# Two attention layers with an added matrix: the second layer mixed one row tile at a time, and bands copied inside SBUF

### What does this kernel compute?

```python
def layer(x, adj, wq, bq, wk, bk, wv, bv):          # x (2048, 256), adj (2048, 2048), all f32
    q, k, v = x @ wq.T + bq, x @ wk.T + bk, x @ wv.T + bv
    att = softmax(q @ k.T * 256 ** -0.5) + adj
    return relu(att @ v)

h = layer(x, adj, weights of layer 0) + (x @ wres.T + bres)
h = layer(h, adj, weights of layer 1) + h
out = layernorm(x + h)                              # no scale, no shift, eps 1e-5
```

### Which lines change?

In the second layer a tile's mixing stands alone. The turned attention of one tile is the weight (128x128 at rest) and v moves through with its 256 columns, so the result comes out row by feature: 48 matmuls of 256 columns per tile in place of 24 of 512. It follows three tiles behind the scores. The residual (x plus the first layer's result) is turned by TensorE ahead of it, copied by ScalarE into the rows, and each tile is added up, normalized and, by pairs, stored on its own. GpSimd makes all low parts of the second layer. VectorE turns tile n - 2, ahead of the division of tile n, where it turned tile n - 1 behind it. At the change of layers all values are made before the second queries. In both layers the bands go straight from partition to partition, 12 DMAs of 64 KB per tile on the SP queue, and the next tile of adj is loaded ahead of them; ScalarE still copies the own band.

```diff
+ROWS_LAG = 3
+ROWS_SLOTS = 3
 ...
             def spread(n):
                 if n >= SLOTS:
                     sp.wait_ge(tile_turned, (n - SLOTS + 1) * GROUP)
                 for i in range(CHUNKS):
                     sp.wait_ge(combined, n * CHUNKS + i + 1)
-                    for at in others(i):
-                        rows_at = slice(at.start * BAND, at.stop * BAND)
-                        sp.dma_start(scratch[n % SLOTS, i, rows_at], mix[rows_at, n % SLOTS, i * BANK:(i + 1) * BANK])\
-                            .then_inc(bounced[i], DMA)
-                for i in range(CHUNKS):
-                    sp.wait_ge(bounced[i], len(others(i)) * DMA * COPIED[n])
-                    for at in others(i):
-                        sp.dma_start(band(bands, i)[:, n % SLOTS, at],
-                                     scratch[n % SLOTS, i].rearrange("(b c) n -> c b n", b=BANDS)[:, at])\
-                            .then_inc(banded[n % SLOTS], DMA)
+                    for b in range(BANDS):
+                        if b != i:
+                            sp.dma_start(band(bands, i)[:, n % SLOTS, b], band(mix, b)[:, n % SLOTS, i * BANK:(i + 1) * BANK])\
+                                .then_inc(banded[n % SLOTS], DMA)
 ...
+            def keep_rest(n):                       # ScalarE
+                act.wait_ge(rest_turned, n - TILES + 1)
 ...
+                nc.scalar.activation(rows_of(n)[:, n % GROUP], rest_ps(n), ACT.Copy).then_inc(rest_kept, 1)
 ...
+            def keep_rows(n):                       # VectorE
 ...
+                dve.wait_ge(mixed, ENTRIES + m * QUARTER)
+                nc.vector.scalar_tensor_tensor(rows, mixed_ps(n), 0.0, rows, ALU.max, ALU.add).then_inc(rows_kept, 1)
+                dve.wait_ge(rows_kept, m)
+                nc.vector.bn_stats(stats[:, k], rows).then_inc(stats_made, 1)
 ...
+            def rows_tile(n):                       # VectorE
+                if n % GROUP == GROUP - 1 and n < ALL - 1:
+                    keep_q(n // GROUP + 1, first_pair)
+                keep_rows(n - ROWS_LAG - 1)
+                if n > TILES + ROWS_LAG + 1:
+                    normalize(n - ROWS_LAG - 2)
+                find_max(n)
+                if n < ALL - 1:
+                    turn_tile(n - 2)
+                finish(n)
 ...
+            def make_rows(n):                       # TensorE
+                m = n - TILES
+                if m >= 2:
+                    pe.wait_ge(rows_kept, m - 1)
+                for q in range(QUARTER):
+                    jj = ENTRIES + m * QUARTER + q
+                    for b in range(2):
+                        if b == 0:
+                            pe.wait_ge(mix_hi, jj + 1)
+                        else:
+                            pe.wait_ge(pool_lo, LO_BY_POOL[jj])
+                        for part in range(QUARTER):
+                            for a in range(2 - b):
+                                ins = nc.tensor.matmul(mixed_ps(n), ring[:, jj % RING, b, part * P:(part + 1) * P],
+                                                       v_hl[:, a, q * QUARTER + part], start=(q + b + part + a == 0),
+                                                       stop=(q == QUARTER - 1 and b == 1 and part == QUARTER - 1))
+                    ins.then_inc(mixed, 1)
 ...
+            values(1, 6, first_pair)
+            free_of_v(TILES // 2 + 5)
+            values(1, 7, second_pair)
+            for c in range(CHUNKS):
+                score(TILES + 3, c)
+            free_of_v(TILES // 2 + 6)
             queries(GROUPS + 1, first_pair)
 ...
+            make_rows(TILES)
 ...
+            for n in range(TILES + GROUP, ALL):
+                for c in range(CHUNKS):
+                    score(n, c)
+                pe.wait_ge(q_lo, 2 * min((n + 1) // GROUP + 1, LAYERS * GROUPS))
+                turn_rest(n - 2)
+                make_rows(n - ROWS_LAG)
+                if n % GROUP == 2 and n < ALL - GROUP:
+                    pe.wait_ge(rest_kept, n - 2 - TILES + 1)
+                    queries(n // GROUP + 1, first_pair)
             turn_last(ALL - 1)
+            turn_rest(ALL - 2)
+            turn_rest(ALL - 1)
+            for n in range(ALL - ROWS_LAG, ALL):
+                make_rows(n)
```

More of the change, by code:

```diff
@@ L38 @@
 LAG = GROUP + 1
-BAND_LOADS = 2 * BANDS - 2
+ROWS_LAG = 3
+ROWS_SLOTS = 3
+BAND_COPIES = BANDS * (BANDS - 1)
+ENTRIES = TILES * QUARTER
 DMA = 16
@@ L49, in by_dve @@
 def by_dve(jj):
-    return jj // BLOCKS % GROUPS == GROUPS - 1 and jj % 2 == 1
-LO_BY_DVE = [sum(by_dve(k) for k in range(jj + 1)) for jj in range(LAYERS * GROUPS * BLOCKS)]
+    return (GROUPS - 1) * BLOCKS <= jj < ENTRIES and jj % 2 == 1
+LO_BY_DVE = [sum(by_dve(k) for k in range(jj + 1)) for jj in range(LAYERS * ENTRIES)]
 def by_copies(n):
@@ L61 @@
 COPIED_OF_SLOT = [sum(by_copies(k) for k in range(n % SLOTS, n + 1, SLOTS)) for n in range(ALL)]
-LO_BY_POOL = [jj + 1 - LO_BY_DVE[jj] for jj in range(LAYERS * GROUPS * BLOCKS)]
+LO_BY_POOL = [jj + 1 - LO_BY_DVE[jj] for jj in range(LAYERS * ENTRIES)]
 def two_layer_attention(nc, x, xT, adj, weights, cols, rows, ident_in, out):
@@ L144, in turned_block, with rows_of, stored_of, mixed_ps @@
             return quarter[:, :, part * P:(part + 1) * P]
-        def rows_of(g):
-            return last_y if g == GROUPS - 1 else y
         x_again = y.rearrange("p k (h n) -> p (k h) n", h=2)
         def ring_block(jj, part):
-            return ring[:, jj % RING, part].rearrange("p (k n) -> p k n", k=GROUP)
+            entry = ring[:, jj % RING, part]
+            return entry if jj >= ENTRIES else entry.rearrange("p (k n) -> p k n", k=GROUP)
+        later_y = turned[:, GROUP - 1, 0:2].rearrange("p h (k c) -> p (h k) c", k=2)
+        def rows_of(n):
+            return y if n // GROUP % 2 == 0 else later_y
+        def stored_of(n):
+            return stored[n % (2 * GROUP) // 2]
+        def mixed_ps(n):
+            return psum[:, 6 + n % 2, 0:D]
+        def rest_ps(n):
+            return psum[:, 4 + n % 2, 0:D]
         ident_loaded, cols_loaded, bv_loaded = sem("ident_loaded"), sem("cols_loaded"), sem("bv_loaded")
@@ L167, in two_layer_attention @@
         x_came, x_added = sem("x_came"), sem("x_added")
-        stored = [sem(f"stored{i}") for i in range(2)]
+        stored = [sem(f"stored{i}") for i in range(GROUP)]
         consts_made, bias_prod_made = sem("consts_made"), sem("bias_prod_made")
@@ L198, in band @@
             return of[i * BAND:(i + 1) * BAND]
-        def others(i):
-            return [at for at in (slice(0, i), slice(i + 1, BANDS)) if at.start < at.stop]
         @block.sync
@@ L221, in load_adj, with next_adj @@
                         .then_inc(adj_loaded[n % SLOTS], DMA)
+            def next_adj(n):
+                if 1 <= n < ALL - 1:
+                    if by_copies(n - 1):
+                        sp.wait_ge(own_copied, COPIED[n - 1] * BANDS)
+                        sp.wait_ge(banded[(n - 1) % SLOTS], DMA * BAND_COPIES * COPIED_OF_SLOT[n - 1])
+                    else:
+                        sp.wait_ge(adj_ordered, n // TILES)
+                    load_adj(n + 1)
             def spread(n):
@@ L242, in load_x_again, with store @@
                     sp.dma_start(x_again[:, c * BANDS:(c + 1) * BANDS], xT_groups[g, c]).then_inc(x_came, DMA)
-            def store(g, pair):
-                of = rows_of(g)[:, 2 * pair:2 * pair + 2]
-                sp.wait_ge(normed, g * GROUP + 2 * pair + 2)
+            def store(n, tiles):
+                g, at = (n - TILES) // GROUP, slice(n % GROUP, n % GROUP + tiles)
+                sp.wait_ge(normed, n - TILES + tiles)
                 for i in range(BANDS):
-                    sp.dma_start(out_groups[g, i, :, 2 * pair:2 * pair + 2], band(of, i)).then_inc(stored[pair], DMA)
+                    sp.dma_start(out_groups[g, i, :, at], band(rows_of(n), i)[:, at]).then_inc(stored_of(n), DMA)
             load_qk(0, 0)
@@ L273, in _ @@
                         load_x_again(g)
[L274 to L281, removed]
+                if n >= TILES + 6 and n % 2 == 0:
+                    store(n - 6, 2)
+            store(ALL - 6, 2)
+            store(ALL - 4, 2)
+            store(ALL - 2, 1)
+            sp.wait_ge(normed, TILES)
+            for i in range(BANDS // 2):
+                sp.dma_start(out_groups[GROUPS - 1, i, :, GROUP - 1], band(rows_of(ALL - 1), i)[:, GROUP - 1])\
+                    .then_inc(stored_of(ALL - 1), DMA)
+            for k in range(GROUP):
+                sp.wait_ge(stored[k], BANDS * DMA * (3 if k == GROUP - 1 else 2))
         @block.gpsimd
@@ L324, in _ @@
             pool.wait_ge(consts_made, 4)
[L325 to L344, removed]
+            for jj in range(ENTRIES):
+                if not by_dve(jj):
+                    keep_lo(jj)
+                if jj >= (GROUPS - 1) * BLOCKS + 6 and jj % GROUP == 2:
+                    add_x(jj % BLOCKS // GROUP - 1)
+            add_x(GROUPS - 1)
```

(188 more changed lines are left out.)

121 lines of the change are left out of this document (44 added, 77 removed).

### Where does the old version spend its time?

One profiled execution on the slowest core, in us unless ns is written; L12 is line 12 of the kernel. 1 busy time (PEld: TensorE's weight loads), 2 busy tenths in 40 slices (PEclk: granted clock), 3 DMA queues, 4 the chain that ended last, 5 costly groups with the idle time before them and its releaser, 6 DMA issues.

```text
span 464.6 us, 6266 instructions
## 1 busy us (share of the span) xinstructions
PE 440.6 (95%) x2084; PEld 366.3 (79%) x2084; DVE 351.0 (76%) x622; ACT 257.7 (55%) x400; POOL 172.7 (37%) x148
## 2 busy tenths in 40 slices
PE   7999979999999999998999998799999999999993
PEld 6888868888888888886789876578888888887782
DVE  3646989766588678899754898787889867997854
ACT  4546646585455665692524654565755475564430
POOL 2200000443444344464982000042556154647561
PEclk9999989999999999999999998999999999999998
DMA  8908898888778878887031777898887898883012
GB/s 274 243 18 225 231 255 253 228 217 209 189 209 226 229 203 219 244 238 155 3 89 45 188 224 231 248 243 259 251 235 227 236 258 242 220 245 91 1 24 67
DMA packets 45375, 89.36 MB, mean 192 GB/s; under 512 B 9116, under 2 KB 17184, under 8 KB 41248
## 3 DMA queue, kind: packets, MB, share of 16 engines
q1 hardware_dynamic: 44128, 88.38, 69.8%
q10 hardware_dynamic: 1152, 0.60, 0.5%
q0 software_dynamic: 64, 0.00, 0.0%
HBM read 63.25 MB, written 25.69 MB: 191 GB/s over the span
## 4 chain that ended last, share of the span: by engine, by line
PE 70%; DVE 14%; ACT 7%; issue 3%; POOL 2%; DMA 2%; SPq 0%; POOLq 0%; DVEq 0%; ACTq 0%
PE psum L985 31%; PE psum L1005 30%; DVE chunk_max L655 5%; ACT probs L444 4%; PE psum L955 4%; PE psum L965 3%; DVE turned L712 2%; POOL ring L301 2%; DMA turned<-x_columns 2%; DVE mix L685 2%; ACT bands L453 1%; PE psum L1024 1%; DVE v_hl L650 1%; DVE probs L679 1%; DVE exp_bias L665 1%
## 5 line engine op out<-in xcount | busy, mean ns | idle before, releaser
L301 POOL TENSOR_TENSOR ring<-turned,ring 128x512 fp32r<-128x512 f32 x112 | 148.3, 1354 | 259.9 <-ACT ring L435 259.9
L985 PE MATMUL psum<-x_hl,q_hl 128*128 128x512 f32 x768 | 184.0, 395 | 7.7 <-ACT probs L444 7.5
L1005 PE MATMUL psum<-ring,v_hl 128*128 128x512 f32 x744 | 175.1, 391 | 3.7 <-ACT ring L435 3.2
L985 PEld LDWEIGHTS psum<-x_hl,q_hl 128*128 128x128 f32 x768 | 145.3, 191 | 39.6 <-issue 9.4
L1005 PEld LDWEIGHTS psum<-ring,v_hl 128*128 128x128 f32 x744 | 138.6, 188 | 35.8 <-issue 4.2
L444 ACT ACTIVATE probs<-psum,exp_bias 128x2048 f32<-128x2048 f32 x32 | 63.1, 1972 | 92.2 <-DVE exp_bias L665 92.1
L655 DVE TENSOR_REDUCE chunk_max<-psum 128x1 f32<-128x512 f32 x128 | 81.7, 679 | 13.8 <-PE psum L985 13.5
L435 ACT ACTIVATE ring<-turned 128x512 fp32r<-128x512 f32 x128 | 72.4, 623 | 28.6 <-PE psum L1005 17.8
L453 ACT ACTIVATE bands<-mix 32x512 f32<-32x512 f32 x120 | 75.4, 629 | 21.2 <-DVE mix L685 19.0
L685 DVE SCALAR_TENSOR_TENSOR mix<-probs,inv_sum,mix 128x512 f32<-128x512 f32 x120 | 82.2, 748 | 1.1
L712 DVE STREAM_TRANSPOSE turned<-bands 128x512 f32<-128x512 f32 x120 | 74.5, 678 | 3.9 <-issue 3.9
(11 more groups left out here) (75 smaller groups left out, 222.4 us busy)
## 6 DMA issues: line engine op xcount, KB each, us to landing
mix<-adj SPq DMA_DIRECT2D x128, 256.0 KB, 5.4
band_scratch<-mix SPq DMA_DIRECT2D x60, 192.0 KB, 4.1
bands<-band_scratch SPq DMA_DIRECT2D x60, 192.0 KB, 2.9
band_scratch<-mix SPq DMA_DIRECT2D x60, 128.0 KB, 3.8
bands<-band_scratch SPq DMA_DIRECT2D x60, 128.0 KB, 2.7
band_scratch<-mix SPq DMA_DIRECT2D x60, 64.0 KB, 3.4
bands<-band_scratch SPq DMA_DIRECT2D x60, 64.0 KB, 2.7
turned<-x_columns SPq DMA_DIRECT2D x4, 512.0 KB, 7.8
```

Source lines behind the costliest of these rows:

```text
L301: pool.tensor_tensor(ring_block(jj, 1), turned_block(jj), ring_block(jj, 0).bitcast(F32), ALU.subtract).then_inc(pool_lo, 1)
L985: ins = nc.tensor.matmul(psum[:, c, :], q_hl[:, gg % 2, a, jc, t * P:(t + 1) * P], x_hl[:, b, jc, c * BANK:(c + 1) * BANK], start=(i == 0 ...
L1005: ins = nc.tensor.matmul(z_ps[:, cc, :], v_hl[:, a, j, cc * P:(cc + 1) * P], ring[:, jj % RING, b], start=(j == 0 and b == 0 and a == 0), ...
```

### What were the times without the change?

| what | value |
|---|---|
| time, median of 3 runs | 464.93 us (464.04 to 465.32) |
| the profiled execution's own time | 466.4 us |
| span of the profile | 464.6 us, mean granted clock 0.989 |
| TensorE matmuls | 440.6 us busy, 95% of the span |
| VectorE | 351.0 us, 76% |
| ScalarE | 257.7 us, 55% |
| GpSimd | 172.7 us, 37% |
| chain that ended last | PE 70%, DVE 14%, ACT 7% |
| HBM | 63.25 MB read, 25.69 MB written |
| scratch for the bands, writes | 60 issues each of 64, 128 and 192 KB, 3.4 to 4.1 us to landing |
| scratch for the bands, reads | 60 issues each of 64, 128 and 192 KB, 2.7 to 2.9 us to landing |

### What did the forecast say?

TensorE was taken to set the time in both layers. From 464.9 us, 5.4 us of dearer matmuls were added, 6.5 us of closed gaps and 2 us at the end taken off: 461.8 us, 8 times in 10 between 456 and 468.

### Did it help?

The kernel now needs 1.1% less time.

The changed kernel took 459.6 us (median of 4 runs, 459.55 to 460.95) beside 465.12 us of the kernel before: a ratio of 0.9893, 95% interval 0.9869 to 0.9917. In the two profiles the span fell from 464.6 to 457.8 us. TensorE is busy for 442.8 us, 97% of it.

The account below looks back on a forecast made before the run.

Parts of the forecast that it names:

- dearer matmuls, 16 tiles: Second layer's mixing: 48 narrow matmuls take 5.8 us per tile in place of 5.44, 5.4 us more by 16 tiles.
- gaps closed in the second layer: Start of the second layer, 260 to 340 us: early values and single-tile mixing fill TensorE's waits, gaining 6.5 of 8.5 us.
- the end behind the last matmul of the mixing: Kernel's end: 9.2 us behind the last matmul shrink to 6.5; new waiting leaves 2 us of that gain.
- TensorE's own work bounds both layers: Both layers: TensorE sets the time, busy for all 50.00 us from 100 to 150 us, VectorE for 37.08.
- The shorter way of the bands gives the first layer next to nothing: First layer: sending bands a shorter way gains next to nothing, as TensorE is full and the DMAs' share is 0.80.
- The new waiting ahead of the last tile's turning: Kernel's end: one tile of mixing less covers the last tile's turning; the wait was charged 0.7 us.
- The strongest way to the other side: Second layer's start: VectorE, busy 31 to 33 of 40 us, keeps gaps open; about 468 us. Slower overall: 0.23.

### Why was the prediction right, and where its terms were off?

The forecast was 461.8 us, in a range of 456 to 468, faster with a chance of 0.60. The kernel took 459.6 us beside 465.1. The direction and the mechanism held; the gain was 5.5 us where the sum had 3.1.

**The main cause.** The gain comes from mixing the second layer tile by tile, with the early values and VectorE's order that go with it. These three were not separated into gains of their own; the early mixing and VectorE's order were each shown to be needed. The three alone, with the bands still going through DRAM and adj loaded as before, took 458.98 us beside 466.77 for the kernel before, a ratio of 0.9818; the whole change has 0.9893. The copies inside SBUF alone made the kernel before slower, 470.06 us beside 466.91. In groups of four tiles no mixing could begin until the fourth tile was turned, so at the start of the second layer TensorE waited for maximum, exponentials and division of each tile; a single tile can be mixed while the fifth tile's scores still wait. TensorE's idle time from 260 to 340 us fell from 6.88 to 0.18 us.

**The terms, from the two traces.** The two profiled executions are 6.8 us apart, the medians 5.5: the profiled one of the kernel before took 466.4 us, 1.3 above its median. So the terms add up to more than the gain of the medians.

| term | forecast | measured |
|---|---|---|
| up to the mixing of the first layer's last four key blocks | 0 | +0.6 us (241.33 to 241.97) |
| dearer matmuls, 16 tiles | +5.4 us | 16 x (5.83 - 5.44) = +6.2 us |
| gaps closed in the second layer | -6.5 us | -8.3 us |
| the rest of that stretch | 0 | -1.4 us |
| the end behind the last matmul of the mixing | -2 us | -4.0 us (9.2 to 5.2) |
| sum | -3.1 us | -6.9 us (spans: -6.8 us) |

The third and the fourth together are what is left: from the start of those last blocks to the end of the last matmul of the mixing it was 455.40 - 241.33 = 214.07 us and is 452.59 - 241.97 = 210.62 us, 3.45 less in spite of 6.2 more, so 9.7. Of these, 6.7 us are the idle time named above, and 1.6 us a set of scores that took 7.28 us, at a granted clock of 0.79 from 282 to 290 us, and now takes 5.7. Where the remaining 1.4 us came from was not followed further.

**TensorE's own work bounds both layers.** Right. In the first layer, from 100 to 150 us, it is busy for all 50.00 us before and after; in the second, from 300 to 430 us, for all 130 us after.

**The shorter way of the bands gives the first layer next to nothing.** Right that it gains nothing. But its cost was put at nothing, and it was not free. The place of the next adj in SBUF is the one that the copies read from, so the load waits until all 12 have landed, and their issue alone takes 7.48 us of the queue; with the scratch it waited for the six writes (3.15 us of issue) and their landing, and for the issue of the reads. So adj comes later: for the last tile of the first layer it is issued at 195.05 us, and at 191.91 us with the scratch. In that tile ScalarE reorders adj ahead of the exponentials; it waits 1.18 us, and the tile takes 1.1 us longer. The +0.6 of the table is this less 0.5 us that the changed kernel was ahead until then, as it was already at 63 us, in the fifth tile; why was not followed. With the copies alone in the kernel before, the same wait at the end of the second layer is 4.32 us, and the last tile takes 3.8 us longer there. In the whole change it is 1.04 us and hidden behind the maximum of the last tile. How much the order of loading matters was seen when the bands went through the scratch again and adj was still loaded one tile ahead, as in the change: VectorE waited 23.4 us for adj and the kernel took 492.97 us, a ratio of 1.0556.

**48 matmuls of 256 columns for 24 of 512 cost 5.4 us.** Right in kind, 0.8 us short; a part of that lies in the sum, as 5.8 less 5.44 us, the forecast's own figures, is 0.36 us a tile and not 0.34, or 5.8 us in all. A narrow matmul takes 5.83 / 48 = 0.1215 us, a wide one (512 columns) 0.227 us, at a granted clock of 1.00: over the columns at 2.4 GHz (0.1067 and 0.2133 us) both have some 14 ns more, and that is paid twice as often. The Trainium skill, "TensorE: Matmul & The Clock Gate", section "Back-to-back issue gap", gives columns / 2.4 + 2.5 ns for a matmul on its own, and about 131 ns at 512 columns as the measured spacing in a stream of weight loads and matmuls. By the first, as an estimate, the change would have cost 16 x 24 x 2.5 ns, about 1 us. The trace shows neither, and it decides.

**The gaps give 6.5 us.** Right in cause, too small by 1.8 us: of the 8.5 us counted there (idle time and the lower clock) I left 2 as a guess, and 0.2 was left. That the early mixing fills the gap was shown by taking it away: with all else of the change kept, and the mixing of the second layer begun only behind the scores of its sixth tile, TensorE waited 5.71 and 3.25 us again and the kernel took 473.16 us, a ratio of 1.0144. That is slower than the kernel before (a span of 471.2 us against 464.6): the dearer matmuls stay, and TensorE is idle 9.1 us from 260 to 340 us where it was 6.9, as some of the values, which the change has moved ahead, stood in these waits before.

**The end gives 2 us.** It gave 4.0. One tile of 256 columns with nothing to turn back leaves 5.2 us behind the last matmul, not 6.5. The new waiting ahead of the last tile's turning, for which I charged 0.7 us, did not come: the last tile's division takes 2.74 us in place of 5.85, as ScalarE now holds back the next high parts, and so GpSimd's low parts, until it is done. A wait came later instead, 0.93 us of TensorE for GpSimd's low parts at 441.69; it is inside the stretch ahead of the end.

**The strongest way to the other side**, that VectorE (maximum, division, turning, and now a sum and moments per tile) holds TensorE, did not happen, but it was near. It hung on the turning of tile n - 2 standing ahead of the division of tile n, in the time in which VectorE waits for the exponentials. With the turning put behind the division, and nothing else changed, a tile took 12.54 us in place of 11.43 and the kernel 474.80 us, a ratio of 1.0172.

### What carries over to other kernels?

When one engine is full and still waits at the start or the end of a stage, look at the size of the unit of work: it can set how soon the next step begins. Smaller units were worth 6.2 us of extra matmuls here, because they filled 6.7 us of idle time and shortened the end by 4 us. When a change joins several parts, run each alone: the copies inside SBUF moved fewer bytes and cost time, by what they did to the load behind them on the same queue. And when work is added per tile, look at which wait it can stand in before looking at busy shares; VectorE at 75% had no room in one order and enough in the other.

### What did the runs show of the hardware?

- With the copies alone in the kernel before, DMA traffic fell from 89.36 to 65.78 MB, and the time rose (ratio 1.0073). The issue of one 64 KB copy from partitions to partitions held the SP queue for 0.62 us (12 in 7.48 us), one write to the scratch of 64 to 192 KB for 0.53 us (6 in 3.15 us), one read of the same sizes for 0.44 to 0.47 us (6 in 2.65 to 2.82 us).
- VectorE's division with two operands in SBUF took 2.74 us for four when GpSimd was idle and 5.85 us beside GpSimd's subtractions, which themselves took 1.66 us each in place of 1.26 (kernel before, last tile). The Trainium skill, "SBUF — State Buffer", section "SBUF: two separate sides", says that such a VectorE operation and a GpSimd operation that reads SBUF contend for a pair of ports, which the one holds for a whole instruction while the other is blocked. The trace agrees in the main: while both ran, one instruction of each came every 1.7 us, where alone they take 0.69 and 1.26 us, 1.94 together. So they nearly took turns; the ports themselves no run here shows.
- Behind a wait of TensorE of 1.8 to 3.3 us for the exponentials one set of scores could take 7.3 us in place of 5.7. The granted clock stood then at the lower of its two levels, 0.50 (1.2 GHz), for a part of the set. It did so in some runs and not in others at the same place: the fifth tile's scores, behind a wait of 2.1 us, took 7.33 us in the changed kernel (granted clock 0.77 from 63.5 to 71 us) and 5.70 us with the tile-wise part alone (1.00), though the program is the same up to there but for the bands and the loading of adj. Not all of the 1.6 us stays: the next scores started at 77.59 and 77.04 us, 0.55 apart where the two had been 0.10 apart, as the matmuls between them waited 0.36 us for ScalarE in the one and 1.52 in the other.
